# A graph network on one core: announced closing branches, and the last fourteen buckets of a max pass taken one by one

## The chip, the core and the metric

The kernel runs on one core of a Trainium2 chip. The core has five engines that follow their own instruction streams and meet at semaphores: PE (matmuls; its weight loads are listed as PEld), DVE (vector work), ACT (activations), POOL (here: gathers by index) and SP (here: DMAs). The metric is the device time of one execution in microseconds; less is better.

## What is computed

Four graph layers over 3125 nodes of 32 features and 100,000 edges, each with a residual sum and a layer norm. The change lies in the second, ten steps of a maximum over edges, and in the loop around the three layers of the third:

```python
def step(f, _):
    up = jnp.maximum(f[edge_dst] - f[edge_src], 0.0) * sqrt_w
    inf_norm = jax.ops.segment_max(up, edge_src, num_segments=n)
    inf_norm = jnp.maximum(inf_norm, 0.0)
    return (f + inf_norm, None)
out, _ = jax.lax.scan(step, signal, None, length=itr)     # itr = 10

x = _layernorm(x + _L0_gnn_ref(x, src, dst), axis=-1)
x = _layernorm(x + _L1_gnn_ref(x, edge_weight, src, dst, 10), axis=-1)
x = _layernorm(x + _L2_gnn_ref(x, edge_index, ...), axis=-1)   # 3 layers
x = _layernorm(x + _L3_gnn_ref(x, edge_index, ...), axis=-1)
```

## The kernel before, in words

The nodes stand as 25 blocks of 128: `rows` and `cross_best` are tiles of 128 partitions x 25 blocks x 32 features, 800 elements to a partition. The edges are sorted into 125 buckets, one for each pair of a group g (5 groups of destination blocks) and a source block h (25); bucket i has g, h = divmod(i, 25).

One pass of the second layer is one turn of a hardware loop (`nc.Fori(0, 10)`, L1345). Inside, 58 steps run as a pipeline: DVE makes one-hot tiles (`hot_block`, L1310), PE gathers differences with them into `acc` (L1435, L1446), ACT moves these out (L1494), PE sums them (L1458), DVE multiplies by the weights (L1517), scans for running maxima (L1523) and turns the result (L1532), and ACT stores it to `best_dram`. POOL follows behind: it takes the buckets in `BUCKET_ORDER`, sorted by the step at which a formula expects them to be complete, waits for that step's landing and gathers each bucket's last row into `group_best[:, g, h, :]` by an indirect DMA (L1398).

At the end of a pass DVE's stream holds, in this order: five instructions that set up `cross_best` (L1548, L1551), the ten one-hot blocks of the next pass (L1310), five maxima of `cross_best` with `group_best[:, g]`, each over all 25 blocks behind a wait for all 25 gathers of its group (L1557, L1558), the sum `rows += cross_best` (L1559) and `split_rows` (L207 to L210), which splits `rows` into three bf16 parts in `parts` by four instructions. `link` puts a semaphore behind each instruction, and DVE waits for it before the next. PE's gathers of the next pass read `parts` as weights.

`phase` closes a turn with a barrier of all engines in which POOL clears the turn's semaphores (L158); the loop's branch (L1345) stands behind it on every engine. The third layer's three turns (L1617) have the same form: PE starts each with 25 matmuls (L1689, L1690), then needs the tile `sources` (L1705), which SP loads (L1647) behind that turn's weights.

Of the kernel before, what the change touches and what calls it, by code (L numbers as in the profile page):

```python
# [25 lines left out]
ALU, ACT, AX = mybir.AluOpType, mybir.ActivationFunctionType, mybir.AxisListType  # L26
# [3 lines left out]
HI = -(-N // P)  # L30
# [30 lines left out]
DST_GROUPS = HI // DST_BLOCKS  # L61
# [21 lines left out]


BUCKET_ORDER = sorted(range(BUCKETS), key=expected_step)
LAST_ENDS = sorted(range(DST_GROUPS), key=lambda g: max(BUCKET_ORDER.index(i) for i in range(g * HI, (g + 1) * HI)))


KEPT_SUBS = tuple(range(1, STEP_SUBS, 2))
# [25 lines left out]
def program(nc, x, src, dst, edge_weight, conv_w, conv_b, wc, bg, W1, b1, W2, b2, W3, b3, W4, b4, out):  # L115
# [55 lines left out]
    with ctx:  # L171
        def sb(name, shape, dt=F32, stack=ctx):
            return stack.enter_context(nc.sbuf_tensor(name, shape, dt))
# [11 lines left out]
        best_row = sb("best_row", [P, BUCKETS], U32)  # L185
# [6 lines left out]
        rows = sb("rows", [P, HI, D])  # L192
# [10 lines left out]
        def split_rows(link, of, cols=slice(0, HI)):  # L203

            left, of = spare[:, cols, :], of[:, cols, :]
            V = nc.vector
            link(V.tensor_copy(parts[:, cols, 0, :], of))  # L207
            link(V.tensor_tensor(left, of, parts[:, cols, 0, :], ALU.subtract))
            link(V.tensor_copy(parts[:, cols, 1, :], left))
            link(V.tensor_tensor(parts[:, cols, 2, :], left, parts[:, cols, 1, :], ALU.subtract))  # L210
# [135 lines left out]
        with ExitStack() as own:  # L346
# [134 lines left out]
            ends_in = [sb(f"ends_in{o}", [P, EF], I32, own) for o in range(2)]  # L481
# [786 lines left out]
        with ExitStack() as own:  # L1268
# [8 lines left out]
            group_best = sb("group_best", [P, DST_GROUPS, HI, D], F32, own)  # L1277
            cross_best = sb("cross_best", [P, HI, D], F32, own)
# [63 lines left out]
                        for b in range(DST_BLOCKS):  # L1342
                            make_hot(k, b, hot_ready)

            with nc.Fori(0, 10):  # L1345
                with phase("vec", "index_in0", "index_in1", "source_in0", "source_in1", "factor_in0", "factor_in1", "factor_in2",
                           "hot_ready", "tile_done", "tile_moved", "sum_done", "risen_ready", "best_ready", "turned_ready",
                           "stored0", "stored1", "stored2", "landed", "complete", "picked", "ends_in0", "ends_in1", "ends_in2", "ends_in3", "ends_in4") as (
                        block, vec, index_in0, index_in1, source_in0, source_in1, factor_in0, factor_in1, factor_in2,
                        hot_ready, tile_done, tile_moved, sum_done, risen_ready, best_ready, turned_ready,  # L1350
                        stored0, stored1, stored2, landed, complete, picked, ends_in0, ends_in1, ends_in2, ends_in3, ends_in4):
                    index_in, source_in = (index_in0, index_in1), (source_in0, source_in1)
                    factor_in, stored = (factor_in0, factor_in1, factor_in2), (stored0, stored1, stored2)
                    ends_in = (ends_in0, ends_in1, ends_in2, ends_in3, ends_in4)
                    LAST1 = STEPS1 - 1

                    @block.sync
                    def _(sp):
# [6 lines left out]
                        for k in range(STEPS1 + 2):  # L1365
# [8 lines left out]
                            if k >= 2:  # L1374
                                c = k - 2
                                sp.wait_ge(turned_ready, c + 1)
                                if c:
                                    pass_landed(c - 1)
                        pass_landed(LAST1)
                        sp.wait_ge(tile_done, TILES)  # L1380
# [10 lines left out]
                    @block.gpsimd  # L1391
                    def _(pool):
                        for i in BUCKET_ORDER:
                            steps_of = pool.value_load(bucket_steps[0:1, i:i + 1], min_val=1, max_val=STEPS1)
                            pool.wait_ge(landed, steps_of)
                            pool.sem_inc(complete, 1)
                            g, h = divmod(i, HI)
                            pool.indirect_dma_start(group_best[:, g, h, :], None, best_dram,  # L1398
                                                    bass.IndirectOffsetOnAxis(ap=best_row[:, i:i + 1], axis=0)).then_inc(ends_in[g], 16)
                        for g in range(DST_GROUPS):  # L1400
                            pool.wait_ge(ends_in[g], 16 * HI)

                    @block.tensor
                    def _(pe):
# [60 lines left out]
                        for k in range(STEPS1):  # L1465
                            for q in range(QUADS):
                                blocks = gather(k, q, blocks)
                                if q == 1 and k:
                                    sum_up(k - 1)
                        sum_up(LAST1)  # L1470
                        pe.wait_ge(turned_ready, STEPS1)
# [26 lines left out]
                    @block.vector  # L1498
                    def _(dve):
                        link = chain(dve, vec)  # L1500
                        V = nc.vector

                        def hot_block(k, b):
                            if not AHEAD <= k < STEPS1 + AHEAD:
                                return
                            if not b:
                                dve.wait_ge(index_in[k // 2 % 2], 16 * index_loads(k // 2))
                                dve.wait_ge(tile_done, (k - 1) * QUADS)
                            make_hot(k, b, hot_ready)

                        def rise_by_weight(c):
                            if c < 0:
                                return
                            dve.wait_ge(sum_done, c + 1)
                            if c >= AHEAD:
                                dve.wait_ge(factor_in[c % 3], 16 * loads_before(c))
                            V.scalar_tensor_tensor(risen[:, :], rise[c % 2][:, :], 0.0, factor[c % 3][:, :], ALU.max, ALU.mult).then_inc(risen_ready, 1)  # L1517

                        def scan_best(c):
                            if c < 0:  # L1520
                                return
                            dve.wait_ge(risen_ready, c + 1)
                            V.tensor_tensor_scan(best[c % 2][:, :], joined[:, c, :], risen[:, :], best[(c - 1) % 2][:, TILE - 1:TILE] if c else 0.0,  # L1523
                                                 ALU.mult, ALU.max).then_inc(best_ready, 1)

                        def turn_best(c):
                            if c < 0:
                                return
                            if c >= 3:
                                dve.wait_ge(stored[c % 3], 16 * (c // 3))  # L1530
                            dve.wait_ge(best_ready, c + 1)
                            V.transpose(best_out[c % 3][:, :], best[c % 2][:, :]).then_inc(turned_ready, 1)  # L1532

                        for k in range(STEPS1 + 2):
                            for b in range(3 if k < STEPS1 else 0):
                                hot_block(k, b)
                            rise_by_weight(k - 2)
                            if k < STEPS1:
                                hot_block(k, 3)
                            scan_best(k - 2)  # L1540
                            if k < STEPS1:
                                hot_block(k, 4)
                            turn_best(k - 2)

                        dve.wait_ge(picked, 1)
                        for q in range(QUADS - 1):
                            to = spare if q else cross_best
                            link(V.tensor_tensor(to[:, :, :], crossing[:, q, :].unsqueeze(2).broadcast_to([P, HI, D]),  # L1548
                                                 rise[STEPS1 % 2][:, q * D:(q + 1) * D].unsqueeze(1).broadcast_to([P, HI, D]), ALU.mult))
                            if q:  # L1550
                                link(V.tensor_tensor(cross_best[:, :, :], cross_best[:, :, :], spare[:, :, :], ALU.max))  # L1551
                        for k in range(STEPS1, STEPS1 + AHEAD):
                            for b in range(DST_BLOCKS):
                                hot_block(k, b)

                        for g in LAST_ENDS:
                            dve.wait_ge(ends_in[g], 16 * HI)  # L1557
                            link(V.tensor_tensor(cross_best[:, :, :], cross_best[:, :, :], group_best[:, g, :, :], ALU.max))  # L1558
                        link(V.tensor_tensor(rows[:, :, :], rows[:, :, :], cross_best[:, :, :], ALU.add))  # L1559
                        split_rows(link, rows)  # L1560

        marks.close()

# [4 lines left out]
        with ExitStack() as own:  # L1568
# [45 lines left out]
            rows_found = own.enter_context(nc.psum_tensor("rows_found", [P, BANK], F32))  # L1614
            REST = DST_GROUPS * BANK

            with nc.Fori(0, 3) as layer:  # L1617
                with phase("vec", "weights_in", "bias_ready", "source_in0", "source_in1", "source_in2", "tile_found", "tile_moved", "found_used",
                           "weighed_ready", "part_ready", "message_ready", "hot_ready", "added", "closed", "flat_ready", "gates_done", "act_done", "out_ready", "out_done", "kept_in0", "kept_in1", "kept_in2") as (
                        block, vec, weights_in, bias_ready, source_in0, source_in1, source_in2, tile_found, tile_moved, found_used,  # L1620
# [559 lines left out]
```

## Time and profile before

| | us |
|---|---|
| median of 3 runs (lowest, highest) | 9704.49 (9704.0, 9709.43) |
| the profiled execution | 9759.08 |
| its span, first to last instruction | 9757.4 |
| the ten max passes in it | about 2600 to 7080 |
| the loop of three layers in it | about 7104 to 8352 |

The rows further below come from the profiled execution. Times in it are microseconds from the start of its span, and durations marked ns are nanoseconds. An entry in square brackets is the time for which the engine stood idle before an instruction, and what released it. A "q" behind an engine's name is its sequencer, which branches, waits and issues DMAs.

### The profile page before, as it was taken

The numbers are of one execution on the slowest core, as the hardware profiler recorded it, in microseconds if no ns is written. First come the engines' busy times: TensorE is split into PE (matmuls) and PEld (weight loads), VectorE is DVE, ScalarE is ACT, GpSimd is POOL, SyncE is SP. The second block draws the span as 40 slices with busy tenths as digits, with TensorE's granted clock in tenths as the row PEclk, the third lists the DMA queues.
The fourth block names the chain that finished last, engine by engine and source line by source line (L and its number), as shares of the span: only waits on it lengthen the run. The fifth ranks groups of instructions, "written<-read, shape, count | busy, mean of one in ns | idle before, by whom it ended". The sixth has DMA issues, their size and how long they took to land. (4 is left out here: it accounts for less than half of the span.)

```text
span 9757.4 us, 138530 instructions
## 1 busy us (share of the span) xinstructions
PE 6234.8 (64%) x41452; PEld 3103.2 (32%) x41922; DVE 6442.9 (66%) x10345; ACT 3422.5 (35%) x4321; POOL 3047.1 (31%) x2943
## 2 busy tenths in 40 slices
PE   3100120038787978778787878787788989465555
PEld 2100120014333434334343434343344545222222
DVE  8864560027677878778777878787888989433333
ACT  0000000002354545445455545454534444132233
POOL 0047427740032323232232323222300000555553
PEclk9999985569998989889898989898989999677777
DMA  2000001138666656656566666565666767100000
GB/s 82 3 13 1 5 22 24 20 101 290 219 221 201 227 198 220 204 198 221 194 227 199 224 196 224 196 221 192 205 251 231 292 234 291 37 21 22 22 21 24
DMA packets 480539, 1462.17 MB, mean 150 GB/s; under 512 B 109553, under 2 KB 145049, under 8 KB 412582
## 3 DMA queue, kind: packets, MB, share of 16 engines
q1 hardware_dynamic: 228800, 1119.91, 32.9%
q10 hardware_dynamic: 157440, 298.89, 8.6%
q0 software_dynamic: 93568, 33.84, 2.8%
q8 instruction: 432, 7.08, 0.3%
q14 instruction: 299, 2.45, 0.1%
HBM read 1160.35 MB, written 292.22 MB: 149 GB/s over the span
## 5 line engine op out<-in xcount | busy, mean ns | idle before, releaser
L1435 PE MATMUL acc<-dst_hot,parts 128*128 128x512 bf16 x11130 | 2923.1, 388 | 696.7 <-issue 422.7
L1494 ACT ACTIVATE parts_out<-acc 96x1024 bf16<-96x1024 f32 x2320 | 2336.2, 1019 | 2132.2 <-PE acc L1446 1776.4
L1398 POOL DMA_INDIRECT group_best<-best_dram,best_row x1250 | 1327.6, 1062 | 3154.8 <-SPq L1361 2850.9
L1310 DVE TENSOR_SCALAR dst_hot<-dst_rows,node_f 128x2048 bf16<-128x2048 int16 x2910 | 2054.0, 741 | 225.4 <-PE acc L1446 180.4
L1435 PEld LDWEIGHTS acc<-dst_hot,parts 128*128 x11600 | 1058.7, 98 | 1942.2 <-issue 811.5
L914 POOL DMA_INDIRECT gathered<-table_dram,source_index x719 | 729.4, 1015 | 1811.2 <-POOLq L158 1296.0
L309 POOL DMA_INDIRECT got<-edges_dram,record_index x928 | 960.0, 1034 | 842.2 <-DVEq L777 548.9
L1446 PE MATMUL acc<-source,parts 128*128 128x128 bf16 x9280 | 925.7, 223 | 12.6 <-DMA source<-source_dram 6.6
L1446 PEld LDWEIGHTS acc<-source,parts 128*128 x9280 | 642.4, 99 | 648.5 <-issue 370.4
L1517 DVE SCALAR_TENSOR_TENSOR risen<-rise,factor 128x512 f32<-128x512 f32 x580 | 400.9, 691 | 648.0 <-remote 318.3
L1523 DVE TENSOR_TENSOR_SCAN best<-joined,best,risen 128x512 f32<-128x512 uint8 x570 | 728.2, 1277 | 0.7
L1249 DVE TENSOR_SCALAR dst_hots_first<-node_row,dst_col 128x640 bf16<-128x640 int16 x464 | 178.9, 386 | 796.0 <-remote 498.4
L1723 PE MATMUL sums_by_dst<-dst_hots,edge_message 128*96 128x512 bf16 x1392 | 547.9, 394 | 17.3 <-DVE dst_hots L1798 2.3
L1768 ACT ACTIVATE found<-rows_found 128x384 bf16<-128x384 f32 x696 | 341.0, 490 | 608.8 <-PE rows_found L1705 608.8
L1723 PE MATMUL sums_by_dst<-dst_kept_in,edge_message 128*96 128x512 bf16 x1392 | 554.2, 398 | 0.3
L2121 DVE SCALAR_TENSOR_TENSOR value<-starts,ps 128x256 f32<-128x256 f32 (+1 forms) x110 | 43.9, 399 | 728.4 <-DMA best_dram<-zero_rows 634.0
L1148 PE MATMUL rows_found_first<-parts,source_made 128*128 x928 | 82.6, 215 | 672.1 <-issue 642.9
L1798 DVE TENSOR_SCALAR dst_hots<-node_row,dst_col 128x640 bf16<-128x640 int16 x1392 | 486.4, 382 | 31.4 <-PE sums_by_dst L1724 1.5
L1200 ACT ACTIVATE found_first<-rows_found_first 128x384 bf16<-128x384 f32 x232 | 113.7, 490 | 1066.7 <-remote 488.4
L380 PE MATMUL turned<-identity,ping 128*128 128x128 f32 x224 | 55.1, 428 | 663.9 <-issue 366.8
L600 PE MATMUL hist<-one_high,one_low 125*128 125x125 bf16 (+1 forms) x1600 | 166.4, 297 | 397.5 <-DVEq L684 370.0
L1532 DVE STREAM_TRANSPOSE best_out<-best 128x512 f32<-128x512 f32 x580 | 407.8, 703 | 2.1
(376 smaller groups left out, 7991.6 us busy)
## 6 DMA issues: line engine op xcount, KB each, us to landing
dst_rows<-step_dst_dram SPq DMA_DIRECT2D x291, 1024.0 KB, 4.5
source<-source_dram SPq DMA_DIRECT2D x291, 1024.0 KB, 6.9
dst_kept_in<-dst_hot_dram SPq DMA_DIRECT2D x174, 1280.0 KB, 5.5
best_dram<-best_out ACTq DMA_DIRECT2D x580, 256.0 KB
factor<-step_weight_dram ACTq DMA_DIRECT2D x560, 256.0 KB
sources<-source_dram SPq DMA_DIRECT2D x174, 512.0 KB, 6.5
dst_hot_dram<-dst_kept SPq DMA_DIRECT2D x58, 1280.0 KB
src_rows<-step_src_dram SPq DMA_DIRECT2D x58, 512.0 KB
```

What stands on the lines that cost most here:

```text
L309: pool.indirect_dma_start(got[:, n, :], None, edges_dram, bass.IndirectOffsetOnAxis(ap=record_index[:, n:n + 1], axis=0)).then_inc(got_in, 16)
L914: pool.indirect_dma_start(gathered[k % 2][:, t, :], None, table_dram, bass.IndirectOffsetOnAxis(ap=source_index[:, at:at + 1], axis=0)).th ...
L1310: nc.vector.tensor_scalar(hot[k % 2][b][:, :], index_rows[k // 2 % 2][:, k % 2, :], node_f[:, b:b + 1], None, ALU.is_equal).then_inc(hot_r ...
L1398: pool.indirect_dma_start(group_best[:, g, h, :], None, best_dram, bass.IndirectOffsetOnAxis(ap=best_row[:, i:i + 1], axis=0)).then_inc(en ...
L1435: nc.tensor.matmul(acc[n % 3][:, 0:TILE], blocks[b], hot[k % 2][b][:, q * TILE:(q + 1) * TILE], start=(b == 0), stop=(b == DST_BLOCKS - 1))
L1446: last = nc.tensor.matmul(acc[n % 3][:, TILE + j * P:TILE + (j + 1) * P], blocks[DST_BLOCKS + j], source[k // 2 % 2][:, k % 2, at:at + P], ...
L1494: act.activation(moved[n % (2 * QUADS)][:, :], acc[n % 3][0:SPLIT, :], ACT.Copy).then_inc(tile_moved, 1)
L1517: V.scalar_tensor_tensor(risen[:, :], rise[c % 2][:, :], 0.0, factor[c % 3][:, :], ALU.max, ALU.mult).then_inc(risen_ready, 1)
L1523: V.tensor_tensor_scan(best[c % 2][:, :], joined[:, c, :], risen[:, :], best[(c - 1) % 2][:, TILE - 1:TILE] if c else 0.0, ALU.mult, ALU.m ...
L1532: V.transpose(best_out[c % 3][:, :], best[c % 2][:, :]).then_inc(turned_ready, 1)
L1723: nc.tensor.matmul(to[0], message[c % 2][:, i, :], one_hot[:, 0:BANK], start=False, stop=False)
L1798: V.tensor_scalar(dst_hot[n % HOTS2][:, :], node_row[:, :], dst_col[:, s:s + 1], None, ALU.is_equal).then_inc(hot_ready, 1)
```

## The change

Both `Fori` loops get `hint_back_edge=True`: at the head of each turn every engine is given an instruction that announces its closing branch. The last 14 buckets of `BUCKET_ORDER` (`LATE_BUCKETS`) get a semaphore each in place of a share in their group's. The five maxima cover the remaining buckets, as one instruction for each stretch of neighbouring blocks; blocks without a late bucket are summed and split right behind them; then the late buckets follow one by one, each with its own max and, where it is the last of its block, that block's sum and split.

```diff
+LATE = 14
+LATE_BUCKETS = BUCKET_ORDER[-LATE:]
+LATE_NODES = sorted({i % HI for i in LATE_BUCKETS})
+
+def early_of(g):
+    return [h for h in range(HI) if g * HI + h not in LATE_BUCKETS]
+
+def stretches(blocks):
+    firsts = [h for h in blocks if h - 1 not in blocks]
+    return [slice(h, next(e for e in range(h, HI + 1) if e not in blocks)) for h in firsts]
+
+LAST_ENDS = sorted(range(DST_GROUPS), key=lambda g: max(BUCKET_ORDER.index(g * HI + h) for h in early_of(g)))
...
-            with nc.Fori(0, 10):
+            with nc.Fori(0, 10, hint_back_edge=True):
...
                             g, h = divmod(i, HI)
+                            done = late_in[LATE_BUCKETS.index(i)] if i in LATE_BUCKETS else ends_in[g]
                             pool.indirect_dma_start(group_best[:, g, h, :], None, best_dram,
-                                                    bass.IndirectOffsetOnAxis(ap=best_row[:, i:i + 1], axis=0)).then_inc(ends_in[g], 16)
+                                                    bass.IndirectOffsetOnAxis(ap=best_row[:, i:i + 1], axis=0)).then_inc(done, 16)
                         for g in range(DST_GROUPS):
-                            pool.wait_ge(ends_in[g], 16 * HI)
+                            pool.wait_ge(ends_in[g], 16 * len(early_of(g)))
+                        for sem in late_in:
+                            pool.wait_ge(sem, 16)
...
                         for g in LAST_ENDS:
-                            dve.wait_ge(ends_in[g], 16 * HI)
-                            link(V.tensor_tensor(cross_best[:, :, :], cross_best[:, :, :], group_best[:, g, :, :], ALU.max))
-                        link(V.tensor_tensor(rows[:, :, :], rows[:, :, :], cross_best[:, :, :], ALU.add))
-                        split_rows(link, rows)
+                            dve.wait_ge(ends_in[g], 16 * len(early_of(g)))
+                            for some in stretches(early_of(g)):
+                                link(V.tensor_tensor(cross_best[:, some, :], cross_best[:, some, :], group_best[:, g, some, :], ALU.max))
+                        for some in stretches([h for h in range(HI) if h not in LATE_NODES]):
+                            link(V.tensor_tensor(rows[:, some, :], rows[:, some, :], cross_best[:, some, :], ALU.add))
+                            split_rows(link, rows, some)
+                        for n, i in enumerate(LATE_BUCKETS):
+                            g, h = divmod(i, HI)
+                            some = slice(h, h + 1)
+                            dve.wait_ge(late_in[n], 16)
+                            link(V.tensor_tensor(cross_best[:, some, :], cross_best[:, some, :], group_best[:, g, some, :], ALU.max))
+                            if all(later % HI != h for later in LATE_BUCKETS[n + 1:]):
+                                link(V.tensor_tensor(rows[:, some, :], rows[:, some, :], cross_best[:, some, :], ALU.add))
+                                split_rows(link, rows, some)
...
-            with nc.Fori(0, 3) as layer:
+            with nc.Fori(0, 3, hint_back_edge=True) as layer:
```

The formula behind `BUCKET_ORDER`, which neither version changes (E is 100,000, BUCKETS 125, P 128, TILE 512, STEPS1 58):

```python
def expected_step(i):
    first, last = (b * (E // BUCKETS + P // 2) // TILE for b in (i, i + 1))
    return last % STEPS1 if first // STEPS1 == last // STEPS1 else STEPS1
```

## Rows read from the trace of the kernel before

**Rows 1.** The page: busy engines (us, share of span, instructions), and one code queue.

```profile
PE 6234.8 (64%) x41452; PEld 3103.2 (32%) x41922; DVE 6442.9 (66%) x10345; ACT 3422.5 (35%) x4321; POOL 3047.1 (31%) x2943
...
q14 instruction: 299, 2.45, 0.1%
```

**Rows 2.** Busy time by stretch; last columns: PE's granted clock, DMA share, GB/s.

```profile
3046.00:3490.00 444.00, 368.55 (x2511) 171.67 (x2558) 351.77 (x480) 233.52 (x232) 134.30 (x125) 0.93 0.65 212
...
3057.00:3166.00 109.00, 102.06 (x723) 48.20 (x734) 92.46 (x128) 65.93 (x65) 25.58 (x23) 1.00 0.70 222
```

**Rows 3.** Timeline, end of the first pass: start, length, engine, line, operation, count, idle before.

```profile
3006.93 0.94 POOL L1398 DMA_INDIRECT group_best<-best_dram,best_row  x1 [0.30 <-issue]
...
3021.87 6.72 DVE L1310 TENSOR_SCALAR dst_hot<-dst_rows,node_f 128x2048 bf16<-128x2048 int16 x10
...
3028.51 2.00 DVE L1558 TENSOR_TENSOR cross_best<-cross_best,group_best 128x800 f32<-128x800 f32 x2
...
3034.12 0.94 POOL L1398 DMA_INDIRECT group_best<-best_dram,best_row  x1 [0.30 <-issue]
3037.47 2.02 DVE L1558 TENSOR_TENSOR cross_best<-cross_best,group_best 128x800 f32<-128x800 f32 x2 [6.96 <-DMA group_best<-best_dram,best_row]
3039.95 0.99 DVE L1558 TENSOR_TENSOR cross_best<-cross_best,group_best 128x800 f32<-128x800 f32 x1 [0.46 <-DMA group_best<-best_dram,best_row]
3040.98 0.99 DVE L1559 TENSOR_TENSOR rows<-rows,cross_best 128x800 f32<-128x800 f32 x1
...
3045.07 0.99 DVE L210 TENSOR_TENSOR parts<-spare,parts 128x800 bf16<-128x800 f32 x1
...
3052.19 0.10 PEld L1435 LDWEIGHTS acc<-dst_hot,parts 128*128 x1 [35.61 <-issue]
```

**Rows 4.** Timeline of DVE: its first instruction in the second pass.

```profile
3060.27 2.08 DVE L1310 TENSOR_SCALAR dst_hot<-dst_rows,node_f 128x2048 bf16<-128x2048 int16 x3 [14.20 <-PE acc L1446]
```

**Rows 5.** DVE's groups by line, ten passes: count | busy us, mean ns | idle before, releasers.

```profile
L1517 DVE SCALAR_TENSOR_TENSOR risen<-rise,factor 128x512 f32<-128x512 f32 x580 | 400.9, 691 | 648.0 <-remote 318.3 <-PE rise L1458 286.8 <-issue 39.9
L1558 DVE TENSOR_TENSOR cross_best<-cross_best,group_best 128x800 f32<-128x800 f32 x50 | 49.4, 988 | 71.9 <-DMA group_best<-best_dram,best_row 71.1
...
L1559 DVE TENSOR_TENSOR rows<-rows,cross_best 128x800 f32<-128x800 f32 x10 | 9.9, 991 | 0.3
```

**Rows 6.** One split line at two sizes: count, ns least/median/most, first and last start.

```profile
L208 DVE TENSOR_TENSOR spare<-gate,parts x15: 324/324/326, 7502.0 to 8349.4; 128x160 f32<-128x160 f32 x15
L208 DVE TENSOR_TENSOR spare<-rows,parts x12: 991/991/992, 2575.4 to 7094.1; 128x800 f32<-128x800 f32 x12
```

**Rows 7.** Timelines of DVE: linked small instructions in three other stretches.

```profile
288.52 0.17 DVE L704 TENSOR_TENSOR fill<-fill,group_int 128x5 f32<-128x5 f32 x1
288.72 0.17 DVE L704 TENSOR_TENSOR filled<-filled,group_int 128x5 f32<-128x5 f32 x1
...
7930.69 0.32 DVE L208 TENSOR_TENSOR spare<-gate,parts 128x160 f32<-128x160 f32 x1
7931.05 0.32 DVE L209 CAST parts<-spare 128x160 bf16<-128x160 f32 x1
...
8642.19 0.20 DVE L980 COPY value<-result 128x32 f32<-128x32 f32 x1
8642.42 2.69 DVE L1003 TENSOR_TENSOR_SCAN result<-inside,value 128x1216 f32<-128x1216 uint8 x1
```

**Rows 8.** The pass loop's own line: closing branches, ns least/median/most.

```profile
L1345 DVEq COMPARE_BRANCH  x10: 56/63/63, 3047.3 to 7080.4; - x10
L1345 PEldq COMPARE_BRANCH  x10: 83/3632/4117, 3047.3 to 7080.4; - x10
```

**Rows 9.** The layer loop's own line, the same columns.

```profile
L1617 PEldq COMPARE_BRANCH  x3: 83/3436/3557, 7518.4 to 8351.7; - x3
```

**Rows 10.** Timeline, start of the third layer turn.

```profile
7945.85 0.90 SPq L1647 DMA_DIRECT2D sources<-source_dram  x2
...
7950.55 0.85 PE L1705 MATMUL rows_found<-parts,sources 128*128 x4 [4.66 <-DMA sources<-source_dram]
```

**Rows 11.** The barrier's line: POOL's clearing of semaphores, ns least/median/most.

```profile
L158 POOLq EVENT_SEMAPHORE_RANGE_CLEAR  x23: 45/173/240, 35.4 to 9757.2; - x23
```

More of the change, by code:

```diff
@@ L85 @@
 BUCKET_ORDER = sorted(range(BUCKETS), key=expected_step)
-LAST_ENDS = sorted(range(DST_GROUPS), key=lambda g: max(BUCKET_ORDER.index(i) for i in range(g * HI, (g + 1) * HI)))
+LATE = 14
[7 more added lines that the diff above has]
+LAST_ENDS = sorted(range(DST_GROUPS), key=lambda g: max(BUCKET_ORDER.index(g * HI + h) for h in early_of(g)))
 KEPT_SUBS = tuple(range(1, STEP_SUBS, 2))
@@ L1343, in _ @@
                             make_hot(k, b, hot_ready)
-            with nc.Fori(0, 10):
+            with nc.Fori(0, 10, hint_back_edge=True):
                 with phase("vec", "index_in0", "index_in1", "source_in0", "source_in1", "factor_in0", "factor_in1", "factor_in2",
                            "hot_ready", "tile_done", "tile_moved", "sum_done", "risen_ready", "best_ready", "turned_ready",
-                           "stored0", "stored1", "stored2", "landed", "complete", "picked", "ends_in0", "ends_in1", "ends_in2", "ends_in3", "ends_in4") as (
+                           "stored0", "stored1", "stored2", "landed", "complete", "picked", "ends_in0", "ends_in1", "ends_in2", "ends_in3", "ends_in4",
+                           "late_in0", "late_in1", "late_in2", "late_in3", "late_in4", "late_in5", "late_in6", "late_in7", "late_in8", "late_in9", "late_in10", "late_in11", "late_in12", "late_in13") as (
                         block, vec, index_in0, index_in1, source_in0, source_in1, factor_in0, factor_in1, factor_in2,
                         hot_ready, tile_done, tile_moved, sum_done, risen_ready, best_ready, turned_ready,
-                        stored0, stored1, stored2, landed, complete, picked, ends_in0, ends_in1, ends_in2, ends_in3, ends_in4):
+                        stored0, stored1, stored2, landed, complete, picked, ends_in0, ends_in1, ends_in2, ends_in3, ends_in4,
+                        late_in0, late_in1, late_in2, late_in3, late_in4, late_in5, late_in6, late_in7, late_in8, late_in9, late_in10, late_in11, late_in12, late_in13):
                     index_in, source_in = (index_in0, index_in1), (source_in0, source_in1)
@@ L1354, in program @@
                     ends_in = (ends_in0, ends_in1, ends_in2, ends_in3, ends_in4)
+                    late_in = (late_in0, late_in1, late_in2, late_in3, late_in4, late_in5, late_in6, late_in7, late_in8, late_in9, late_in10, late_in11, late_in12, late_in13)
                     LAST1 = STEPS1 - 1
```

## The prediction

> **What bounds the kernel now.** I read the page first: DVE and PE are busy 66% and 64% of the span, so neither fills it, and the stage of the ten max passes has to be read by itself [rows 1]. The view of stretches gives one pass: 444 us with PE busy 369 us and DVE 352 us [rows 2]. The body of a pass is thus a pipeline of PE and DVE that both edits leave alone. What they touch lies between two passes, where PE does nothing, and there I read the timeline of all engines at the end of the first pass [rows 3]. The reader is to see a chain. DVE makes the ten one-hot blocks of the next pass until 3028.59. It takes two of the five group maxes at once, idles 6.96 us until the gathered buckets of the third group have landed, takes two more, idles 0.46 us, and takes the fifth from 3039.95. Then come the sum (L1559) and the four instructions of the split (L207 to L210), each over all 25 blocks, up to 3046.06. Only then does the barrier open, and PE loads its first weights at 3052.19. The next pass is led by PE: DVE's first one-hot in it starts 14.20 us later and was released by PE [rows 4]. So a microsecond more or less on DVE behind 3028.5, or on PE between the barrier and its first weights, moves all that follows.
>
> **The tail now, over ten passes.** From the groups by line: the 50 group maxes hold DVE 49.4 us and wait 71.9 us for landings; the sum holds it 9.9 us and so does each of the four split lines [rows 5]. That is 49.4 + 71.9 + 5 x 9.9 + 1.5 (five small gaps of 0.3) = 172.3 us, or 17.2 us a pass. In the first pass it is 3046.06 - 3028.51 = 17.55.
>
> **The tail afterwards: count.** Sorting the 125 buckets by the step that their formula gives, the last fourteen are blocks 5 to 9 of group 1, 15 to 18 of group 2, 24 of group 3 and 0 to 3 of group 4: fourteen different blocks. What stays early is 25, 20, 21, 24 and 21 blocks of the five groups. Groups 1 and 2 fall into two stretches each, so the early maxes are 7 instructions over 111 blocks. Eleven blocks have no late bucket (4, 10 to 14, 19 to 23): three stretches, each with a sum and four splits, 15 instructions over 55 block-widths. Each late bucket then has a max, and since no block comes twice, its own sum and four splits: 14 x 6 = 84 instructions of one block, 32 elements. Together that is 106 instructions in place of ten, over (111 + 55 + 84) x 32 = 8000 elements, which is exactly what the ten cover now (10 x 800). No work is saved; it is cut up.
>
> **The tail afterwards: price.** The same split line at two sizes gives the price: 324 ns for 160 elements, 991 for 800 [rows 6], so 1.042 ns an element and 157 ns a piece. Each waits for the one before through its semaphore: the split at 7930.69 is followed at 7931.05, so 0.034 us more [rows 7]. One instruction costs 0.191 us + 1.042 ns an element, and one of a single block 0.225 us. Two rows bound that: instructions of 5 elements follow each other every 0.20 us (288.52, 288.72), and a copy of 32 elements every 0.23 (8642.19, 8642.42) [rows 7]. I take 0.225, from the same instruction. The sum: 106 x 0.191 + 8000 x 0.001042 = 20.2 + 8.3 = 28.6 us. With 0.20 or 0.235 for a single block it is 26.5 or 29.4.
>
> **Does anything wait inside it?** The late gathers are POOL's last fourteen, issued from 3006.93 to 3034.12, and the last had landed at 3039.95 [rows 3]. The seven early maxes and the 15 instructions for the eleven blocks take 22 x 0.191 + 166 x 32 x 0.001042 = 9.7 us, so the first late bucket is taken at 3038.2, and the last, 13 x 1.35 us further, at 3055.8. All fourteen have long landed: the waits of now, 7.2 us a pass, are filled with work, but that work is longer than the waits. Behind DVE's waits nothing is queued but DVE's own tail. POOL's order of gathers stays, only the semaphore that a landing raises is another; POOL's extra waits and SP's loads for the next pass hang on landings alone and end ahead of DVE. The tail ends 28.6 - 17.2 = 11.4 us later in each of ten passes: **+114 us**, with bounds +93 and +122.
>
> One place speaks for the change: the Trainium skill, "VectorE: DVE Perf Modes", section on the TRN2 errata, quotes a table by which a VectorE instruction costs 58 cycles plus its elements at 0.96 GHz, and says itself that local measurements found about 150. By the 58 cycles the estimate for the tail is 14.7 us; [rows 6] give 157 ns, so the trace does not follow that table.
>
> **The closing branch.** PE's branch at the end of the pass loop takes 83 ns at the least and 3.6 us in the median of ten [rows 8]; the one of 83 ns is the tenth, which is not taken. Nine are taken: 9 x 3.63 = 32.7 us. DVE leaves its branch in 0.06 us [rows 8]. I read this as PE waiting for the code at the head of the loop, and the change as fetching it while PE stands at the barrier. What remains is 9 x 0.083 and an announcement per pass, which I bound by 0.06 us from DVE's branch. Gain: 32.7 - 0.7 - 0.5 = 31.5, **-32 us**, bounds 0 and -32. What is late next? DVE's first one-hot is released by PE and moves with it [rows 4].
>
> The second loop (3 layers) has the same branch, 3.4 to 3.6 us twice [rows 9]. But PE runs its first 25 matmuls and then idles 4.66 us for `sources`, which SP issues only at 7945.85, behind the weights [rows 10]. The gain there falls into that wait: 0. When a loop is left, the announced code is the wrong one; I take 0, with a bound of 3.6 us for each of two loops.
>
> **Small terms.** The fourteen semaphores lengthen the clearing on POOL, 45 to 240 ns today by how many there are [rows 11]: at most 0.1 us a pass, +1 us in all. DVE's fourteen more waits are already met, so they cost nothing.
>
> **Sum.** +114 - 32 + 1 = +83 us. The profiled execution took 9759.08 us and would take 9842; the median of the runs shown, 9704.49, lies 54.6 us under it, and I put the same difference on it: 9787 us. About 0.2%, some 19 us, can be told from no change.
>
> **The rivals.**
> - *The announcement does nothing* (chance 0.15): PE still waits 3.4 us and more behind its branch. Speaking for it: the wait is PE's alone, whose 41,452 matmuls and 41,922 weight loads make by far the longest code [rows 1]. Against it: PE stands over 35 us before that branch with nothing to do [rows 3]. Time: 9787 + 32 = 9819. The Trainium skill, "Runtime: NRT & Kernel Launch", section on instruction fetch, calls prefetching purely sequential; by that rule this rival would hold, and no row here shows an announced branch.
> - *The small instructions are cheap* (0.05), the case on the other side. If one costs less than (17.2 - 8.3) / 106 = 84 ns beside its elements, the tail becomes shorter than now; with the branch's gain the kernel is faster below 113 ns. At 60 ns it ends 2.5 us earlier in each pass: -25 - 32 + 1 = -56, 9648 us. It needs DVE to overlap instructions that now wait for each other; [rows 6, 7] show 191 ns at every size.
> - *The body gives back* (0.07). PE's granted clock is 1.00 (2.4 GHz) over the first 109 us of a pass and 0.93, a mix of that and 1.2 GHz, over the whole [rows 2], and DVE waits 648 us in all for the sums [rows 5]. If a PE that has rested 11 us longer stalls less behind that, up to half of the tail's loss returns: 9787 - 57 = 9730. All ten rests are alike, so the trace doesn't tell.
> - *DVE waits for code in the longer tail* (0.09). Code comes in pieces of 2.45 MB / 299 = 8.2 KB on one queue [rows 1]; if one more piece a pass stalls DVE as long as PE's branch, that is +36: 9823.
>
> **How the numbers follow.** My forecast, slower by the small instructions and helped by the branch, has 0.64. The range 9742 to 9832 takes in the price bounds (9766 to 9795, 7 more for the exits), both slower rivals and little of the body's giving back. Faster by over 0.2%: 0.07 (the cheap case and a large giving back). Within 0.2%: 0.05. Slower: 0.88.
>
> **What would show it.** The first max would still start behind the ten one-hots; from there to the last split I expect 28.6 us without an idle of DVE over 0.1 us, single-block instructions of 191 ns and 0.225 apart, and no wait for a landing. PE's branch should read about 0.1 us ten times, and the first weights 2.5 us instead of 6.1 behind the last split; the wait for `sources` in the layers should grow by 3.4. The prediction is wrong if single-block instructions follow each other faster than 113 ns plus their elements, if DVE still waits for a bucket, or if the nine branches keep their 3.6 us.

## The result, and the profile after

Ten runs of each kernel: before 9710.07 us (9665.02 to 9750.42), after 9824.18 us (9789.65 to 9834.99). The ratio is 1.0112 with an interval of 1.0091 to 1.0133, so the change costs 109 us (88 to 129; here and below a difference is the ratio less one, times the median of before, not the difference of two medians). The profiled execution after took 9809.35 us, 50 us more than the one before.

The tail first. The timeline of all engines at the end of the first pass, after, answers to [rows 3]:

```profile
3008.20 6.73 DVE L1324 TENSOR_SCALAR dst_hot<-dst_rows,node_f 128x2048 bf16<-128x2048 int16 x10
...
3014.85 5.06 DVE L1579 TENSOR_TENSOR cross_best<-cross_best,group_best 128x672 f32<-128x672 f32 x7
...
3019.95 0.19 DVE L1581 TENSOR_TENSOR rows<-rows,cross_best 128x32 f32<-128x32 f32 x1
...
3021.03 0.95 POOL L1416 DMA_INDIRECT group_best<-best_dram,best_row  x1 [0.30 <-issue]
...
3024.64 0.19 DVE L1587 TENSOR_TENSOR cross_best<-cross_best,group_best 128x32 f32<-128x32 f32 x1
3024.86 0.19 DVE L1589 TENSOR_TENSOR rows<-rows,cross_best 128x32 f32<-128x32 f32 x1
3025.09 0.18 DVE L221 CAST parts<-rows 128x32 bf16<-128x32 f32 x1
...
3043.10 0.19 DVE L224 TENSOR_TENSOR parts<-spare,parts 128x32 bf16<-128x32 f32 x1
...
3046.73 0.10 PEld L1455 LDWEIGHTS acc<-dst_hot,parts 128*128 x1 [43.80 <-issue]
```

No DVE row of this tail carries a wait in brackets any more. From the first max at 3014.85 to the end of the last split at 3043.29 it is 28.44 us, where [rows 3] have 17.55. The tail reads 28.43 to 28.45 in every pass. Behind it PE's first weights come 3.44 us later instead of 6.13. From the start of the ten one-hots to those weights the first pass now takes 3046.73 - 3008.20 = 38.53 us; before it was 3052.19 - 3021.87 = 30.32.

DVE's groups by line and shape over the ten passes, after (columns as in [rows 5]):

```profile
L1537 DVE SCALAR_TENSOR_TENSOR risen<-rise,factor 128x512 f32<-128x512 f32 x580 | 401.0, 691 | 607.0 <-PE rise L1478 298.7 <-remote 292.2 <-issue 14.7
L222 DVE TENSOR_TENSOR spare<-rows,parts 128x32 f32<-128x32 f32 x150 | 28.8, 192 | 5.2
...
L221 DVE CAST parts<-rows 128x32 bf16<-128x32 f32 x150 | 27.2, 181 | 5.1
...
L1587 DVE TENSOR_TENSOR cross_best<-cross_best,group_best 128x32 f32<-128x32 f32 x140 | 26.8, 191 | 4.8
```

Each piece of 32 elements takes 181 to 192 ns, with 5.2 / 150 = 0.034 us in front of it. The 71.9 us of waits for landings in [rows 5] have gone from the group maxes.

The two loops' own lines and the clearing of semaphores, after (ns least/median/most; they answer to [rows 8, 9, 11]):

```profile
L1359 PEldq BRANCH_PREFETCH_HINT  x10: 36/40/45, 2596.5 to 6672.6; - x10
...
L1359 DVEq COMPARE_BRANCH  x10: 63/69/92, 3044.8 to 7113.7; - x10
L1359 PEldq COMPARE_BRANCH  x10: 80/374/453, 3044.9 to 7113.8; - x10
```

```profile
L1647 PEldq COMPARE_BRANCH  x3: 80/363/406, 7557.8 to 8391.3; - x3
```

```profile
L172 POOLq EVENT_SEMAPHORE_RANGE_CLEAR  x26: 44/178/246, 35.1 to 9807.0; - x26
```

In the median PE's branch fell from 3632 to 374 ns, and an announcement of 40 ns stands at the head of each turn. Three clearings were added (26 for 23): in each layer turn the run of semaphore numbers is now cleared in two pieces.

The start of the third layer turn, after (timeline, answers to [rows 10]):

```profile
7989.12 0.84 PE L1735 MATMUL rows_found<-parts,sources 128*128 x4 [6.25 <-DMA sources<-source_dram]
```

The branch in front of it is 3.2 us shorter, and the wait for `sources` 1.6 us longer. The rest went elsewhere: the 24 matmuls between them took 7.57 us instead of 6.96, and SP came to its load of `sources` 0.9 us sooner behind its own branch.

The page, after, beside [rows 1]: DVE has 960 instructions more, the 96 added in each of ten passes.

```profile
PE 6224.4 (63%) x41452; PEld 3092.1 (32%) x41922; DVE 6589.3 (67%) x11305; ACT 3428.5 (35%) x4321; POOL 3058.9 (31%) x2943
```

**Where the 50 us between the two profiles lie.** I cut each trace at PE's first weights of a pass, the end of its tenth one-hot, its last split, and the loops' branches.

| us | before | after | difference |
|---|---|---|---|
| ten tails | 171.8 | 283.6 | +112 |
| last split to PE's first weights, nine times | 55.8 | 29.6 | -26 |
| three layer turns | 1271.2 | 1277.4 | +6 |
| ten bodies | 4250 | 4201 | -49 |
| ahead of the passes | 2601.1 | 2597.8 | -3 |
| behind the layers | 1405.6 | 1416.1 | +10 |

The first three rows hold what the change touches: +92 us. The other three move without it too, as the next section shows for the bodies and the stretch behind the layers (1395 us in e0_same, where the same code took 1406).

The +6 us of the layers lies whole between the pass loop's last branch and the closing branch of the first layer turn: 438.0 us before, 444.0 after. The second and third turn take 416.6 us each before, 416.7 after.

### The profile page after: what moved, and what is told of

It reads as the page before. It is cut to its first block and busy times, and to the rows that moved or that the text cites. A ratio compares the mean times of both kernels' runs of the same rounds, so it can differ in the third digit from the quotient of the medians.

```text
span 9807.4 us, 139804 instructions
## 1 busy us (share of the span) xinstructions
PE 6224.4 (63%) x41452; PEld 3092.1 (32%) x41922; DVE 6589.3 (67%) x11305; ACT 3428.5 (35%) x4321; POOL 3058.9 (31%) x2943
## 5 line engine op out<-in xcount | busy, mean ns | idle before, releaser
L1416 POOL DMA_INDIRECT group_best<-best_dram,best_row x1250 | 1360.3, 1088 | 3147.8 <-SPq L1378 2739.9
```

## The experiments

The first four kernels ran one after the other on one chip, beside the kernel before with a median of 9659.33 us over 23 runs; the last four likewise at another time, with 9716.38 us over 22.

**e0_same.** The kernel before, unedited.

> The kernel before, unchanged, against itself: ratio 1.000, and a second profile of it. My theory says that the small gain of 50 us between the two profiled executions (9759 and 9809) against 109 us between the timed ones is the body of the passes, which differs from one execution to the next: the first profile of the kernel before had 4250 us of body in ten passes, this one should have some 4200 at the same tails (17.2 us a pass) and branches (3.6 us). The rival, that the change itself made the body shorter by 49 us, wants 4250 again.

Measured: 9653.32 us, ratio 0.9995 (0.9977 to 1.0014). Its profiled span, though, is 9619.2 us against 9757.4 for the same code, and its ten bodies take 4122 us against 4250. DVE's groups by line show the place, e0_same first and then a later kernel, e5_late4:

```profile
L1517 DVE SCALAR_TENSOR_TENSOR risen<-rise,factor 128x512 f32<-128x512 f32 x580 | 400.9, 691 | 541.8 <-PE rise L1458 284.8 <-remote 234.4 <-issue 18.1
```

```profile
L1537 DVE SCALAR_TENSOR_TENSOR risen<-rise,factor 128x512 f32<-128x512 f32 x580 | 401.1, 692 | 665.1 <-remote 323.9 <-PE rise L1478 307.4 <-issue 33.3
```

DVE's work here is equal to 0.2 us; its idle ahead of it is 541.8 us here and 648.0 in [rows 5], for the same code, and 665.1 in e5_late4. The expectation's rival, that the change itself made the body 49 us shorter, wanted 4250 again; unchanged code moves by 128 us without it. The ten bodies took 4122 to 4165 us in the first four kernels and 4179 to 4254 in three of the last four (e4_segments moves work into them), as the two medians of the kernel before differ by 57 us. The mean tail of DVE code as it was before repeats within 0.2 us (17.05 to 17.18). One pair of profiles can't weigh this change by its spans; cut by stage it can.

**e1_announce.** The announcements alone.

```diff
-            with nc.Fori(0, 10):
+            with nc.Fori(0, 10, hint_back_edge=True):
...
-            with nc.Fori(0, 3) as layer:
+            with nc.Fori(0, 3, hint_back_edge=True) as layer:
```

> The announced branches alone, the tail as before. Theory: PE's branch falls from 3.6 to 0.37 us, which with the announcement's own instruction leaves 3.0 us a pass between the last split and PE's first weights; nine passes, -27 us, ratio 0.997; the layers gain nothing, since PE waits for its sources behind 25 matmuls. Rival 1, that the next pass is held by its loads and not by PE's code: 0 us, ratio 1.000, with a longer wait for dst_rows or source at the start of a pass. Rival 2, that leaving a loop costs what entering it gains: -20 us.

Measured: 9638.84 us, 0.9975 (0.996 to 0.999), 24 us faster. The pass loop's own line:

```profile
L1345 PEldq COMPARE_BRANCH  x10: 80/372/455, 3029.4 to 6938.0; - x10
```

The nine stretches from last split to PE's first weights have a mean of 3.19 us, against 6.45 in e0_same: 9 x 3.26 = 29 us. The announcement works, and by about what it should. Of the rivals, the first (0 us) is out; the second (-20 us) lies inside the interval, and the stages speak against it: the three layer turns with the way into them are 2.5 us longer than in e0_same, not 7.

Code comes over DMA queues of its own, and their packets show what the branch waits for. The page's line for queue 8, which carries 16 KB packets, is for e0_same and then e1_announce:

```profile
q8 instruction: 432, 7.08, 0.3%
```

```profile
q8 instruction: 423, 6.93, 0.3%
```

In all ten profiles together, 55 back edges of the two loops are taken without an announcement. In each of them a packet on queue 8 starts 0.9 to 2.1 us behind the start of PE's branch, and PE leaves the branch 1.1 to 1.5 us after that packet has landed. With an announcement PE has left after 0.35 to 0.46 us, and the first packet behind the branch starts at 1.0 us or later. So without it PE waits for code, and with it the first code of the turn is already there. Each later pass has one packet fewer (26 for 27). Whether the code was fetched ahead or kept from the turn before, the packets do not tell.

**e2_late.** The late buckets alone: the change's diff without its two `hint_back_edge=True`.

> The late buckets alone, branches not announced. Theory: the tail is 106 instructions x 0.191 us + 8.3 us = 28.5 us in place of 17.2, so +112 us in ten passes; the fourteen semaphores cost 0.3 us more a pass and a second clearing in each of the three layers, +5; together +117, ratio 1.012. If more than that is in it (the measured +109 with the branches' gain of 27 taken off would make it +136), the body or the layers must show it in the stages.

Measured: 9778.39 us, 1.0113 (1.0087 to 1.0139), 109 us slower (84 to 134). The tail is 28.35 us a pass. The cost of the change is all in this part. The two parts together, -24 + 109 = +85, lie near the forecast's +83; with intervals of 14 and 25 us to either side they hold the +109 measured for both too. The expected +5 for a second clearing in each layer turn isn't there: from the pass loop's last branch to the layers' last it is 1271.1 us, and 1272.1 in e0_same.

**e3_repeat.** The tail made as long with whole-width instructions: eleven more maxima a pass, each of an already taken group.

```diff
                             link(V.tensor_tensor(cross_best[:, :, :], cross_best[:, :, :], group_best[:, g, :, :], ALU.max))
+                        for _ in range(11):
+                            link(V.tensor_tensor(cross_best[:, :, :], cross_best[:, :, :], group_best[:, 0, :, :], ALU.max))
```

> The kernel before with eleven more whole-width maxima ahead of the sum (group 0 taken again, which changes no value): 11 x 1.026 = 11.3 us more tail a pass, the same length as the change adds, without small instructions, semaphores or announcements. If the length of the tail is all that counts, +113 us, ratio 1.0116. If a body behind a longer rest of PE is faster (the rival of the prediction that gives back half), +57, ratio 1.006. If small instructions cost something beyond their length (code, semaphores), the late buckets alone come out well above this one.

Measured: 9762.45 us, 1.0100 (1.0076 to 1.0123), 97 us slower (73 to 119). DVE's groups by line:

```profile
L1560 DVE TENSOR_TENSOR cross_best<-cross_best,group_best 128x800 f32<-128x800 f32 x110 | 109.2, 993 | 3.7
L1558 DVE TENSOR_TENSOR cross_best<-cross_best,group_best 128x800 f32<-128x800 f32 x50 | 49.4, 988 | 71.3 <-DMA group_best<-best_dram,best_row 70.6
```

The eleven take 109.2 + 3.7 = 113 us. The interval holds the whole of it, and half, 57 us, would be 1.006 and lies outside. Eleven long instructions cost what the 96 short ones more cost, within the intervals, so no effect beyond the length of the tail can be told. A body that gives back less than some 40 us isn't excluded by the time; the ten bodies, 4125 us here and 4165 in e2_late against 4122 in e0_same, show none.

**e4_segments.** The same idea with fewer cuts: late are the first ten blocks of group 1, block 18 of group 2 and the first four of group 4, taken in three stretches, and three of the ten one-hots are moved behind the early part. That is 34 instructions for the tail instead of 106, with both announcements.

```diff
+LATE = {1: range(0, 10), 2: range(18, 19), 4: range(0, 4)}
+EARLY = ((0, slice(0, 25)), (3, slice(0, 25)), (1, slice(10, 25)), (2, slice(0, 18)), (2, slice(19, 25)), (4, slice(4, 25)))
...
+                        for k, b in ahead[:7]:
+                            hot_block(k, b)
+                        for g, some in EARLY:
+                            dve.wait_ge(ends_in[g], 16 * (HI - len(LATE.get(g, ()))))
+                            best_of(g, some)
+                        close(slice(10, 18))
+                        close(slice(19, 25))
+                        for k, b in ahead[7:]:
+                            hot_block(k, b)
+                        for g, some in ((1, slice(4, 10)), (2, slice(18, 19)), (4, slice(0, 4))):
+                            dve.wait_ge(late_in[g], 16 * len(LATE[g]))
+                            best_of(g, slice(LATE[g].start, LATE[g].stop))
+                            close(some)
```

> Branches announced, and the tail cut at three places only: six maxima of what has landed early, sums and splits of blocks 10 to 17 and 19 to 24, three of the ten one-hots moved behind them, then blocks 4 to 9, 18 and 0 to 3, each behind its group's last gathers. 34 instructions in place of 106: 34 x 0.191 + 8.3 = 14.8 us without an idle, against 17.2 before and 28.5 in the change. If the number of instructions sets the tail as long as no landing is waited for, it is 2.4 us a pass shorter than before: -24, with the branches -27, together -51 us, ratio 0.9947. The rival, that the tail ends with the last landing and what depends on it, whatever is done ahead, gives 17 us again and the branches' gain alone, 0.997.

Measured: 9679.91 us, 0.9959 (0.9939 to 0.9978): 40 us faster than before (21 to 59), where -51 was expected. It beats the kernel before and the change; e1_announce's 24 us (10 to 39) overlap with it, so the time doesn't tell what the cuts add to the announcements. The stages do. The timeline at the end of its first pass:

```profile
3021.76 4.73 DVE L1311 TENSOR_SCALAR dst_hot<-dst_rows,node_f 128x2048 bf16<-128x2048 int16 x7
...
3026.41 4.77 DVE L1557 TENSOR_TENSOR cross_best<-cross_best,group_best 128x800 f32<-128x800 f32 x6
...
3035.03 2.08 DVE L1311 TENSOR_SCALAR dst_hot<-dst_rows,node_f 128x2048 bf16<-128x2048 int16 x3
3037.02 0.48 DVE L1557 TENSOR_TENSOR cross_best<-cross_best,group_best 128x320 f32<-128x320 f32 x1
...
3042.15 0.29 DVE L211 TENSOR_TENSOR parts<-spare,parts 128x128 bf16<-128x128 f32 x1
...
3047.16 0.10 PEld L1439 LDWEIGHTS acc<-dst_hot,parts 128*128 x1 [30.69 <-issue]
```

DVE goes from the one-hots to the last split without a wait, 3042.44 - 3021.76 = 20.68 us, where [rows 3] need 24.19. The rival of the same length as before is out. Some 0.8 us of that comes from cheap casts and not from filled waits: the eight casts of 128, 192 and 256 elements take 226, 260 and 293 ns, where the price of the prediction says 290, 357 and 424. But PE's first weights come 4.72 us behind the last split, not the 3.19 of e1_announce. In the line that closes a block, POOL's drain is what grew; e4_segments, then e1_announce:

```profile
L152 POOLq DRAIN  x21: 34/5457/8350, 2.6 to 9670.0; - x21
```

```profile
L151 POOLq DRAIN  x21: 34/3416/8907, 2.6 to 9588.5; - x21
```

In the passes it begins 17.1 us behind the start of the one-hots and ends at 22.6, 1.9 us behind DVE's last split: the next wait in the row. In the mean the weights come 25.4 us behind the start of the one-hots instead of 30.1; 9 x 4.7 = 42 us, and 40 were measured. With the announcements alone (e1_announce) it is 27.0 us, so the cuts brought 1.6 us of the 4.7 and the announcement the rest. Why the drain takes 2 us more here, and not in the change with its fourteen late semaphores (3416 ns there too), was not tried.

**e5_late4.** The change with `LATE = 4` and four late semaphores.

> The change with LATE at 4 in place of 14: by the same count 52 instructions over the same 8000 elements, 52 x 0.191 + 8.3 = 18.3 us of tail, with no wait for a landing; +11 us in ten passes, -27 from the branches, ratio 0.998. If a late bucket cost something of its own (its semaphore, its wait), 10 buckets fewer would take off less than the 10.3 us a pass that 54 instructions make.

Measured: 9718.87 us, 0.9985 (0.9962 to 1.0008). The tail is 17.71 us a pass, half a microsecond over that of before, and the loop's end 3.23. DVE's groups show why: four blocks are closed one by one, the rest in stretches.

```profile
L1587 DVE TENSOR_TENSOR cross_best<-cross_best,group_best 128x32 f32<-128x32 f32 x40 | 7.7, 191 | 1.4
```

With -29 from the loop's end and +5 from the tail it should be 24 us faster; the interval (37 faster to 8 slower) holds that and no change. Ten late buckets fewer took 28.36 - 17.71 = 10.65 us off the tail (from the last one-hot on), for 10.3 expected from 54 instructions: a late bucket costs its instructions and next to nothing of its own.

**e6_pass_loop** and **e7_layer_loop.** One announcement each, one run each.

```diff
-            with nc.Fori(0, 10):
+            with nc.Fori(0, 10, hint_back_edge=True):
```

> Only the pass loop's branch announced. In the two profiles with both loops announced the first of the three layers took 417.7 and 420.1 us, against 414.6 to 416.0 in four without. Theory: that comes from the layers' own announcement, so here it is below 416. Rival: leaving the announced pass loop spoils the code ahead for what follows, so here it is above 417. Between the passes 3.2 us from the last split to PE's first weights, as with both.

```diff
-            with nc.Fori(0, 3) as layer:
+            with nc.Fori(0, 3, hint_back_edge=True) as layer:
```

> Only the layer loop's branch announced. Theory: turns two and three of the layers stay at 416.5 us each, since PE then waits for its sources 6 us in place of 4 to 5; the first stays above 417; passes keep 6.1 us and more between the last split and PE's first weights. If the announcement were worth something in the layers, turns two and three are 3 us shorter each.

Measured: 9702.8 and 9703.58 us. The runs are too few for a time; the layer loop's own line tells where each turn begins. First e6_pass_loop, then e7_layer_loop:

```profile
L1617 SPq MOVE  x4: 38/38/46, 7042.2 to 7877.4; - x4
...
L1617 SPq COMPARE_BRANCH  x3: 45/50/55, 7460.8 to 8293.6; - x3
...
L1617 PEldq COMPARE_BRANCH  x3: 79/3622/3895, 7460.9 to 8293.7; - x3
```

```profile
L1617 SPq MOVE  x4: 34/40/46, 7037.4 to 7871.1; - x4
...
L1617 SPq COMPARE_BRANCH  x3: 50/60/75, 7453.9 to 8288.4; - x3
...
L1617 PEldq COMPARE_BRANCH  x3: 80/407/422, 7454.0 to 8288.5; - x3
```

The first layer turn takes 7460.8 - 7042.2 = 418.6 us with the pass loop announced and 416.5 with the layer loop announced. Over all ten profiles it is 416.7 to 420.1 us in the five with an announced pass loop and 414.6 to 416.5 in the five without. So the theory of e6_pass_loop failed and its rival held: some 3 us (418.4 against 415.5 in the mean) follow an announced pass loop when it is left. For the same reason e7_layer_loop's first turn isn't above 417, as its expectation had it.

SP's timeline shows a pause in that turn, at its loads of `sources`. First the kernel before, then the change:

```profile
7112.52 0.90 SPq L1647 DMA_DIRECT2D sources<-source_dram  x2
```

```profile
7147.57 5.22 SPq L1677 DMA_DIRECT2D sources<-source_dram  x2
```

The second load comes 0.5 us behind the first in the five profiles without an announced pass loop and 4.7 to 4.9 us behind it in the four with both loops announced; in e6_pass_loop it is the third load that comes late. Each time an 8 KB packet on the other code queue, 14, starts 1.3 to 2.0 us ahead of the late load. This fits an SP that waits for code; that the 3 us come from it wasn't tested.

In e7_layer_loop PE's branch falls from 3.6 to 0.4 us and the turns behind it take 416.8 and 417.7 us, no less than e0_same's 416.6 and 416.4: in the layers the announcement buys nothing.

## Where the prediction was right, and where not

The time fell into the range, 37 us over the forecast, and the sign and the mechanism hold: the tail's price, the filled waits and the branch that waits for code are each shown. Of the 37, 6 are the median of before, which came out at 9710 instead of 9704; the change itself is +109 where +83 was forecast, and +83 is just outside the interval's 88. By stages, two terms missed most: the layers, put at nothing, took +6, and the loop's end, put at -31 with the semaphores, gave -26.

- **The tail's price: right.** 106 linked instructions were put at 28.6 us; 28.44 were measured, in each pass, and +112 us over ten for the +114 forecast. 0.191 us and 1.042 ns an element hold for 32 elements (191 ns and 0.034 us between), read from two sizes of one line [rows 6]. Casts of some widths fall under that line (e4_segments). The fixed part is 157 ns. The Trainium skill, "VectorE: DVE Perf Modes", section on the TRN2 errata, has a table of 58 cycles, which this trace doesn't follow; the about 150 cycles that the same section reports from measurements are 156 ns at its 0.96 GHz, and with those it agrees.
- **No wait inside it: right.** The late gathers are issued up to 3021.03, the first late bucket is taken at 3024.64 without idling. The waits of 7.2 us a pass were filled, with more work than they were long.
- **The closing branch: the sum nearly right, the terms not.** The forecast was 0.1 us for an announced branch; PE still takes 0.37, and the rest of the way from last split to PE's weights is 0.28 us longer than without (2.81 in e1_announce, 2.52 in e0_same). Against that an unannounced branch took 3.9 to 4.1 us in the mean of each of four other profiles, over the 3.63 of [rows 8]. The measured gain is 26 us against the profiled execution of before and 29 us in e1_announce over e0_same, for 32 forecast. Two readings were off. The 35.61 us of [rows 3] run to PE's first weights and take in the branch itself; ahead of the branch PE rested 30.7 us. And the code that PE waits for comes in pieces of 16 KB on queue 8, not in the 8.2 KB of the queue that [rows 1] show. The rival that the announcement does nothing had a chance of 0.15 and is out by the measured branch (3632 to 374 ns): the first code of an announced turn is there. The Trainium skill, "Runtime: NRT & Kernel Launch", section on instruction fetch, calls prefetching purely sequential; the announced branches here don't follow that.
- **The layer loop at nothing: right, the sign of its wait too, its size not.** The wait for `sources` grew by 1.3 and 1.6 us, not 3.4. The second and third turn didn't get shorter.
- **The exits at nothing: missed, within their bound.** Some 3 us in the first layer turn behind the pass loop (bound 3.6), and in this pair of profiles, with the way into it, the whole +6 of the layers.
- **Semaphores at +1: missed a place.** The closing takes 0.10 us a pass longer (2.91 for 2.81), as forecast. That each layer turn clears in two pieces was not foreseen; e2_late clears so too and its layers are no longer for it.
- **The rivals.** The body gives back half: out by e2_late and e3_repeat; a small part can't be told. Small instructions cheap: out by 191 ns. DVE waits for code in the tail: its idle there is 3.6 us a pass, which is 106 x 0.034 and nothing besides.

What the touched stages show is +92 us; the timed median says +109 (88 to 129). The 17 between them are less than half the interval's width and less than the bodies swing; no stage was found that holds them.

## What to carry to other kernels

Price a cut by its count first: 96 more linked instructions cost 96 x 0.19 us a pass, and waits of 7.2 us can't pay for that. Late buckets taken as three stretches, with three one-hots placed ahead of them, brought 1.6 us a pass by the stages, which the timed runs alone can't tell. Announce the back edge of a loop whose head is the next thing on the path, and look for what the first instruction behind it waits for: in the layers that is a load, and nothing was won. And when the body of a kernel swings by more than the edit is worth, compare profiles by stage, and times over many runs.

## What was not expected of the hardware

- An announced branch isn't free: 374 ns on PE against 80 where it is not taken, and 40 ns for the announcement. DVE's branch had nothing to win: it takes 63 to 92 ns with it (L1359), 56 to 63 without [rows 8].
- DVE's wait for the sums, in the same code, is 541.8 us in one execution and 648.0 in another.
- POOL's drain at the end of a block took 5.46 us instead of 3.41 in e4_segments and ended behind DVE. It is unexplained.
- A cast of 128x192 (260 ns, e4_segments) is faster than one of 128x160 (320 ns, after). Casts of 32 elements take 181 ns, of 800 take 986.
- The first layer turn is some 3 us longer behind an announced pass loop. In that turn SP pauses 4 us and more between two loads, up to a code packet; that the pause is the cause was not tested.
